# Softmax row sums in an attention kernel: adding the probability blocks in pairs, on both heads at once, before they go into the accumulator

## The chip, the cores and the metric

The kernel runs on all eight cores of one Trainium2 chip (trn2). Each core computes half of the query tokens of one of four sequences, with no exchange between cores. The metric is the device time of the slowest core in microseconds (us), from the first to the last instruction and what lies around them.

## The reference

One transformer layer, cut to what matters here:

```python
q = _rmsnorm((x @ Wq).reshape(b, s, H, DH), q_gamma)      # H=16, DH=128
k = _rmsnorm((x @ Wk).reshape(b, s, KVH, DH), k_gamma)    # KVH=4
v = (x @ Wv).reshape(b, s, KVH, DH)
scores = jnp.einsum('bqhd,bkhd->bhqk', q, k) * DH ** (-0.5)
scores = jnp.where(causal, scores, jnp.finfo(scores.dtype).min)
attn = jax.nn.softmax(scores, axis=-1)
out = jnp.einsum('bhqk,bkhd->bqhd', attn, v).reshape(b, s, H * DH) @ Wo + x
# then: x = x + out; a layernorm; a gated FFN (2048 -> 6144 -> 2048, weights rounded to fp8); residual
```

x is (4, 4096, 2048) in fp32. The softmax is computed as exp(score + bias) without a running maximum. Its denominator, the sum over all keys of the exponentials, is what the change computes in another way.

## The kernel before

**Stages.** First all keys and values of the sequence are projected and kept in SBUF (`khat`, `vtok`). Then four query chunks of 512 tokens follow, `for qc in range(NQC)` (line 465). Each has a layernorm of its queries, the attention, and the output projection (`ps<-attno,wofc`). Last comes the FFN, whose matmuls are the `fuse`, `gbuf`, `ubuf` and `dbuf` rows.

**Attention.** In a chunk, `attention(hg)` (line 660) runs for eight head groups `hg` of two heads (`hp` = 0, 1). The loop over `k` (line 679) takes one block of 128 keys per step; chunk qc has K_QC = 8, 16, 24 or 32 blocks. The first KB = 8*qc of them (0, 8, 16, 24) need no causal mask and are called interior below; the last eight are multiplied by a mask. In step k and for each head TensorE does two matmuls of 512 columns: `ps<-pbt,vtok` adds probabilities times values of block k-1 (below: AV), then `ps<-qhat,khat` makes the scores of block k (below: S). ScalarE turns the scores into probabilities, `pbt<-ps,biasB,rall` (below: exp), in bf16. VectorE multiplies by the mask where there is one.

**Buffers.** The scores have one PSUM bank per head. The probabilities live in the tile `pbt`, of three slots of 1024 columns, 512 per head: slots 0 and 1 are used in turn by even and odd k, slot 2 holds sums. `lacc` is a pair of PSUM banks (PS_L0, PS_L1), 1024 columns in fp32.

**The denominator before.** For interior blocks VectorE adds the 1024 columns of each block to `lacc` (line 747). At k = KB it copies `lacc` to slot 2 as bf16 (line 759, `v_stg`), and TensorE sums that over the partitions with a matmul against a column of ones, one per head (`lacc<-pbt,ones`), into the same banks. For masked blocks VectorE adds the two blocks of an odd/even pair, 512 columns, for each head by itself (line 739), and TensorE adds each such pair with a ones matmul (line 698 and the one for k == K_QC). Then `mk_fin` (line 778) forms the reciprocal: ScalarE takes a logarithm (`rowb<-lacc`) and an exponential (`rlrow<-rowb`), TensorE spreads the row over the partitions (`lacc<-rlrow,ones_r`), VectorE copies it (`rlB<-lacc`) and scales the output (`attno<-ps,rlB`). The part for head 0 runs at step 0 of the next group, that for head 1 at step 1.

**What sets the order.** Every engine works strictly in the order in which the code issues to it, and waits on counting semaphores: T of TensorE, V of VectorE, S of ScalarE. Each VectorE and ScalarE operation also waits for the one before it on its own engine (lines 114 and 127). While group hg runs, the work for group hg+1 is called after set steps (line 813 on): `part1`, 32 projection matmuls (`ps<-xnn,wqhg`), after step 2; `part2` and `part2b`, a chain of small operations that normalise the queries (`qsq<-qraw`, rows in `rowb`, `rBq<-ps`, `qhat<-qraw,qg_sb,rBq`), after steps 4, 6, 6, 8 in chunk 0 and 5, 7, 8, 10 in the others. Group 7 of a chunk has no such work beside it.

Exp of block k may overwrite its slot only after the readers of block k-2. For the interior that is this wait (line 719); in masked steps it waits for a pair sum of its own head:

```python
if 2 <= k <= KB + 1:
    wait("scalar", "V", v_acc[max(k - 2, 1)])
elif k >= KB + 2:
    wait("scalar", "V",
         v_pair[hp][k - 1 if k % 2 == 0 else k - 2])
```

## Time and profile before

| what | value |
|---|---|
| median of the timed runs | 6398.02 us (two runs, 6370.62 and 6425.42) |
| the profiled execution, its own time | 6349.62 us |
| its span, first to last instruction | 6347.8 us |
| the eight cores in it | 6312.2 to 6347.8 us |
| busy share of the span | TensorE 70%, VectorE 31%, ScalarE 27% |
| chain that ended last | TensorE 50%, ScalarE 18%, VectorE 15%, DMA 9%, issue 6% |

Times in rows are microseconds from the start of the span unless they are said to be ns. In the names of a row `out<-in` are the program's tiles; a matmul of 512 columns has a duration of 376 to 634 ns depending on the clock, but the next one can start earlier, since they are pipelined. L112, L124 and L132 are the helper lines that issue every matmul, every ScalarE and every VectorE operation, so rows are told apart by their tiles. PEclk is the clock granted to TensorE, 1.00 for 2.4 GHz and 0.50 for 1.2 GHz.

### The profile page before, as it was taken

To read this page: it belongs to the slowest core of one execution; us is meant where nothing else is said; L and a number is where in the kernel's file an instruction comes from. 1 tells how busy PE (TensorE), PEld (TensorE's weight loads), DVE (VectorE), ACT (ScalarE), POOL (GpSimd) and SP (SyncE) were. 2 spreads that over 40 slices of the span, in tenths; PEclk is the share of its full clock that TensorE was granted. 3 is DMA by queue.
4 is the path that set the end of the run, shared out by engine and by line. 5 is a ranking of instruction groups with operands and counts; after the bars stand their busy time and mean duration, and the time that the engine had idled before them with its cause. 6 is when DMAs were issued, how large, how long until landed. Compare 5 with 4: busy or idle time off the path is not lost.

```text
span 6347.8 us, 56064 instructions; the slowest of 8 cores (6312.2 to 6347.8 us)
## 1 busy us (share of the span) xinstructions
PE 4457.4 (70%) x16200; PEld 1547.3 (24%) x16200; DVE 1980.7 (31%) x3095; ACT 1699.4 (27%) x2511; POOL 293.9 (5%) x231
## 2 busy tenths in 40 slices
PE   4555546665666656666556666659997899999998
PEld 1111111111111211111111111224443334444443
DVE  2333324433444244444345455331113000111000
ACT  3232323312444035554145556000000000000000
POOL 0000000000000100000000000100000010000000
PEclk8666556676667767777677777779998999999999
DMA  4111021144110711101610100665667897556797
GB/s 87 53 35 45 27 47 20 20 70 57 14 20 1 105 21 14 20 1 24 89 20 7 20 1 1 78 94 38 40 40 80 76 76 55 38 37 40 47 80 69
DMA packets 670613, 271.13 MB, mean 43 GB/s; under 512 B 541286, under 2 KB 611942, under 8 KB 670318
## 3 DMA queue, kind: packets, MB, share of 16 engines
q0 software_dynamic: 598576, 147.86, 32.1%
q1 hardware_dynamic: 71742, 119.68, 7.4%
q8 instruction: 143, 2.34, 0.2%
q14 instruction: 152, 1.25, 0.1%
HBM read 532.77 MB, written 33.57 MB: 89 GB/s over the span
## 4 chain that ended last, share of the span: by engine, by line
PE 50%; ACT 18%; DVE 15%; DMA 9%; issue 6%; DVEq 1%; ACTq 1%; SPq 1%; POOLq 0%
PE ps L112 38%; PE lacc L112 12%; ACT pbt L124 10%; DMA wofc<-wo 5%; ACT xnn L124 4%; ACT rowb L124 3%; DVE pbt L132 3%; DVE rowb L132 2%; DVE xnn L132 2%; DVE lacc L132 2%; DMA dbuf<-dw 2%; DVE xtmp L132 1%; ACT rlrow L124 1%; DMA x1f<-x1s 1%; DVE rlB L132 1%
## 5 line engine op out<-in xcount | busy, mean ns | idle before, releaser
L124 ACT ACTIVATE pbt<-ps,biasB,rall 128x512 bf16<-128x512 f32 x1280 | 995.5, 778 | 774.1 <-PE ps L112 518.3
L112 PE MATMUL ps<-pbt,vtok 128*128 128x512 bf16 x1280 | 626.7, 490 | 516.4 <-ACT pbt L124 285.1
L112 PE MATMUL lacc<-fuse,dbuf 128*128 128x512 bf16 x3072 | 700.9, 392 | 121.5 <-DVE outt L132 96.6
L112 PE MATMUL ps<-xn,gbuf 128*128 128x512 bf16 x3072 | 697.2, 380 | 81.0 <-DVE xn L132 81.0
L112 PE MATMUL ps<-xn,ubuf 128*128 128x512 bf16 x3072 | 694.4, 379 | 0.0
L112 PE MATMUL ps<-qhat,khat 128*128 128x512 bf16 x1280 | 640.9, 505 | 5.8 <-DVE qhat L132 5.8
L124 ACT ACTIVATE gact<-ps,gs_sb 128x512 bf16<-128x512 f32 x192 | 131.9, 687 | 1623.0 <-PE ps L112 1623.0
L132 DVE SCALAR_TENSOR_TENSOR fuse<-ps,us_sb,gact 128x512 bf16<-128x512 f32 x192 | 144.2, 751 | 1185.2 <-PE ps L112 1185.2
L132 DVE TENSOR_TENSOR lacc<-lacc,pbt 128x1024 f32<-128x1024 f32 x336 | 414.1, 1232 | 271.5 <-ACT pbt L124 267.0
L112 PE MATMUL ps<-attno,wofc 128*128 128x512 bf16 x1024 | 302.3, 462 | 199.1 <-DMA wofc<-wo 190.6
L112 PEld LDWEIGHTS lacc<-fuse,dbuf 128*128 128x128 fp8e4 x3072 | 306.2, 100 | 516.2 <-issue 180.5
L112 PEld LDWEIGHTS ps<-pbt,vtok 128*128 128x128 bf16 x1280 | 130.9, 102 | 1181.3 <-issue 1174.5
L112 PEld LDWEIGHTS ps<-xn,gbuf 128*128 128x128 fp8e4 x3072 | 301.2, 98 | 445.9 <-issue 85.3
L112 PEld LDWEIGHTS ps<-xn,ubuf 128*128 128x128 fp8e4 x3072 | 300.6, 98 | 362.5
L112 PE MATMUL ps<-xnn,wqhg 128*128 128x512 bf16 x1024 | 273.3, 420 | 74.3 <-DVE xnn L132 74.3
L132 DVE TENSOR_TENSOR pbt<-pbt,mask_sb 128x512 bf16<-128x512 bf16 x512 | 217.7, 425 | 342.9 <-ACT pbt L124 328.2
L112 PE MATMUL ps<-xnn,wk_sb 128*128 128x512 bf16 x512 | 177.1, 476 | 148.9 <-DVE xnn L132 148.9
L132 DVE SCALAR_TENSOR_TENSOR outt<-lacc,ds_sb,x1g 128x512 f32<-128x512 f32 x64 | 48.0, 750 | 712.4 <-PE lacc L112 708.6
L124 ACT ACTIVATE rowb<-rowb,epsb 1x1 f32<-1x1 f32 (+1 forms) x80 | 30.3, 379 | 741.1 <-DVE rowb L132 741.1
L112 PE MATMUL lacc<-pbt,ones 128*1 128x512 bf16 x304 | 147.3, 499 | 90.2 <-DVE pbt L132 90.1
L112 PE MATMUL lacc<-xnn,ones 128*1 128x512 bf16 x256 | 149.6, 585 | 86.7 <-ACT xnn L124 42.5
L112 PEld LDWEIGHTS ps<-attno,wofc 128*128 128x128 bf16 x1024 | 112.8, 114 | 387.4 <-issue 321.5
(100 smaller groups left out, 2910.0 us busy)
## 6 DMA issues: line engine op xcount, KB each, us to landing
xtt<-xT SPq DMA_DIRECT2D x128, 256.0 KB, 2.9
wqhg<-wq POOLq DMA_DIRECT2D x32, 1024.0 KB, 10.1
wofc<-wo POOLq DMA_DIRECT2D x64, 512.0 KB, 10.8
gbuf<-gw POOLq DMA_DIRECT2D x48, 512.0 KB, 11.0
ubuf<-uw POOLq DMA_DIRECT2D x48, 512.0 KB, 15.2
dbuf<-dw POOLq DMA_DIRECT2D x32, 768.0 KB, 22.6
xtt<-xq SPq DMA_DIRECT2D x64, 256.0 KB, 8.2
x1s<-x1t SPq DMA_DIRECT2D x64, 256.0 KB, 7.2
```

Of the source, the lines that this page charges most:

```text
L112: eng.matmul(o, l, r, start=st, stop=sp))
L124: eng.activation(out=o, in_=i, func=f, **kw).then_inc(sem["S"], 1))
L132: getattr(eng, n)(*a, **kw).then_inc(sem["V"], 1))
```

## The change

Only the denominator in `attention` is changed. Every odd step, masked or not, VectorE adds the two blocks of the pair over all 1024 columns (both heads) into slot 2, in bf16 (`v_pair[k]`). In even steps from 2 to K_QC-2 it adds slot 2 to the fp32 accumulator `lacc` (a copy for the first pair). At step K_QC-2 it copies the accumulator as bf16 to a place that is free then: columns of `attno` that the next group will fill, or the two `rBq` tiles for group 7. TensorE takes that copy with two ones matmuls in step K_QC-1 and the last pair, still in slot 2, with one per head in step K_QC. The other ones matmuls are gone. The wait of exp is now the same in all steps: at even k for the pair sum of step k-1, at odd k for that of step k-2.

```diff
--- before.py
+++ after.py
@@ -668,8 +668,7 @@
                         s_exp = {0: {}, 1: {}}
                         t_cmb = {0: {}, 1: {}}
                         v_mask = {0: {}, 1: {}}
-                        v_pair = {0: {}, 1: {}}
-                        v_acc = {}
+                        v_pair = {}
                         inj = {}
                         for kk, fn in inject:
                             inj.setdefault(kk, []).append(fn)
@@ -695,12 +694,8 @@
                                     mm(ps[AVB[hp]][:, :],
                                        vtok[:, j * 512 + kvh * 128: j * 512 + (kvh + 1) * 128],
                                        pslot(j % 2, hp), j == 0, j == K_QC - 1)
-                                    if k >= KB + 3 and k % 2 == 1:
-                                        wait("tensor", "V", v_pair[hp][k - 2])
-                                        mm(ps[LB[hp]][0:1, :], ones1[:, :],
-                                           pslot(2, hp), KB == 0 and k == 3, False)
                                     if k == K_QC:
-                                        wait("tensor", "V", v_pair[hp][k - 1])
+                                        wait("tensor", "V", v_pair[k - 1])
                                         mm(ps[LB[hp]][0:1, :], ones1[:, :],
                                            pslot(2, hp), False, True)
                                 if k < K_QC:
@@ -716,11 +711,9 @@
                                     if k == 0:
                                         wait("scalar", f"BB{wb_}", st["bbd"])
                                         gwait("scalar", gd.get(f"pb_all{hp}"))
-                                    if 2 <= k <= KB + 1:
-                                        wait("scalar", "V", v_acc[max(k - 2, 1)])
-                                    elif k >= KB + 2:
+                                    if k >= 2:
                                         wait("scalar", "V",
-                                             v_pair[hp][k - 1 if k % 2 == 0 else k - 2])
+                                             v_pair[k - 1 if k % 2 == 0 else k - 2])
                                     s_exp[hp][k] = act(
                                         pslot(k % 2, hp), ps[SBK[hp]][:, :], AF.Exp,
                                         bias=biasB[:, wb_ * 2 + hp: wb_ * 2 + hp + 1],
@@ -736,32 +729,44 @@
                                             ALU.mult, inc=True)
                                     else:
                                         v_mask[hp][k] = None
-                                    if k % 2 == 1 and k > KB:
-                                        if not v_mask[hp][k]:
-                                            wait("vector", "S", s_exp[hp][k])
-                                        v_pair[hp][k] = vop(
-                                            "tensor_tensor", pslot(2, hp),
-                                            pslot(k % 2, hp),
-                                            pslot((k - 1) % 2, hp), ALU.add,
-                                            inc=True)
-                            if 1 <= k < KB:
-                                wait("vector", "S", s_exp[1][k])
-                                if k == 1:
-                                    v_acc[1] = vop("tensor_tensor", lacc[:, :],
-                                                   pbt[:, 0:1024], pbt[:, 1024:2048],
-                                                   ALU.add, inc=True)
+                            if k % 2 == 1 and k < K_QC:
+                                if not v_mask[1][k]:
+                                    wait("vector", "S", s_exp[1][k])
+                                v_pair[k] = vop(
+                                    "tensor_tensor", pbt[:, 2048:3072],
+                                    pbt[:, (k % 2) * 1024:(k % 2) * 1024 + 1024],
+                                    pbt[:, ((k - 1) % 2) * 1024:((k - 1) % 2) * 1024 + 1024],
+                                    ALU.add, inc=True)
+                            if k % 2 == 0 and 2 <= k <= K_QC - 2:
+                                if k == 2:
+                                    vop("tensor_copy", lacc[:, :], pbt[:, 2048:3072])
                                 else:
-                                    v_acc[k] = vop("tensor_tensor", lacc[:, :],
-                                                   lacc[:, :], pbt[:, (k % 2) * 1024:
-                                                                    (k % 2) * 1024 + 1024],
-                                                   ALU.add, inc=True)
-                            if k == KB and KB > 0:
-                                v_stg = vop("tensor_copy", pbt[:, 2048:3072], lacc[:, :],
-                                            inc=True)
+                                    vop("tensor_tensor", lacc[:, :], lacc[:, :],
+                                        pbt[:, 2048:3072], ALU.add)
+                                if k == K_QC - 2:
+                                    if hg < 7:
+                                        stg = [attno[:, (2 * hg + 2 + i) * 512:
+                                                     (2 * hg + 3 + i) * 512]
+                                               for i in range(2)]
+                                        v_stg = vop("tensor_copy",
+                                                    attno[:, (2 * hg + 2) * 512:
+                                                          (2 * hg + 4) * 512],
+                                                    lacc[:, :], inc=True)
+                                    else:
+                                        stg = [rBq[0][:, :], rBq[1][:, :]]
+                                        gwait("vector", gd.get("rBq0"))
+                                        gwait("vector", gd.get("rBq1"))
+                                        vop("tensor_copy", stg[0], lacc[:, 0:512])
+                                        v_stg = vop("tensor_copy", stg[1],
+                                                    lacc[:, 512:1024], inc=True)
+                            if k == K_QC - 1:
                                 wait("tensor", "V", v_stg)
-                                mm(ps[LB[0]][0:1, :], ones1[:, :], pslot(2, 0), True, False)
-                                mm(ps[LB[1]][0:1, :], ones1[:, :], pslot(2, 1), True, False)
-                                tinc()
+                                mm(ps[LB[0]][0:1, :], ones1[:, :], stg[0], True, False)
+                                mm(ps[LB[1]][0:1, :], ones1[:, :], stg[1], True, False)
+                                t_row = tinc()
+                                if hg == 7:
+                                    gd["rBq0"] = ("T", t_row)
+                                    gd["rBq1"] = ("T", t_row)
                             for fn in inj.get(k, ()):
                                 fn()
                         for fns in prei.values():
```

**VectorE, the end of the last head group of chunk 3.** `lacc` is the accumulator, `pbt,mask_sb` the mask, `pbt<-pbt` a pair sum. Before, from the last interior steps on:

```order
L132 TENSOR_TENSOR lacc<-lacc,pbt 128x1024 x22
L132 TENSOR_TENSOR pbt<-pbt,mask_sb 128x512 x2
L132 CAST pbt<-lacc 128x1024
L132 TENSOR_TENSOR pbt<-pbt,mask_sb 128x512
L132 TENSOR_TENSOR pbt<-pbt 128x512
L132 TENSOR_TENSOR pbt<-pbt,mask_sb 128x512
L132 TENSOR_TENSOR pbt<-pbt 128x512
L132 TENSOR_TENSOR pbt<-pbt,mask_sb 128x512 x3
```

Now, in the group before it, from the last interior steps on:

```order
L132 TENSOR_TENSOR pbt<-pbt 128x1024
L132 TENSOR_TENSOR lacc<-lacc,pbt 128x1024
L132 TENSOR_TENSOR pbt<-pbt 128x1024
L132 TENSOR_TENSOR pbt<-pbt,mask_sb 128x512 x2
L132 TENSOR_TENSOR lacc<-lacc,pbt 128x1024
L132 TENSOR_TENSOR pbt<-pbt,mask_sb 128x512 x2
L132 TENSOR_TENSOR pbt<-pbt 128x1024
```

and the end of the same group, from step K_QC-2 on (`attno<-lacc` is the cast of the accumulator, `rlB<-lacc` already belongs to the reciprocal):

```order
L132 TENSOR_TENSOR pbt<-pbt,mask_sb 128x512 x2
L132 TENSOR_TENSOR lacc<-lacc,pbt 128x1024
L132 CAST attno<-lacc 128x1024
L132 TENSOR_TENSOR pbt<-pbt,mask_sb 128x512 x2
L132 TENSOR_TENSOR pbt<-pbt 128x1024
L132 COPY rlB<-lacc 128x512
```

The run of 22 accumulations is now a pair sum and an accumulation in turn, accumulations also stand between the masks, and the cast has moved from the first masked step to just ahead of the last one.

**TensorE, the masked steps of a group of chunk 3.** `pbt,vtok` is AV, `qhat,khat` is S, `lacc<-...,ones` a ones matmul. Before, at the first masked step:

```order
L112 MATMUL ps<-pbt,vtok 128x512
L112 MATMUL ps<-qhat,khat 128x512
L112 MATMUL lacc<-pbt,ones 1x512 x2
L112 MATMUL ps<-pbt,vtok 128x512
L112 MATMUL ps<-qhat,khat 128x512
```

and three steps on, where a pair sum is taken up (this comes three times in a group):

```order
L112 MATMUL ps<-pbt,vtok 128x512
L112 MATMUL lacc<-pbt,ones 1x512
L112 MATMUL ps<-qhat,khat 128x512
L112 MATMUL ps<-pbt,vtok 128x512
L112 MATMUL lacc<-pbt,ones 1x512
L112 MATMUL ps<-qhat,khat 128x512
```

Now, from step K_QC-1 on:

```order
L112 MATMUL ps<-qhat,khat 128x512
L112 MATMUL lacc<-attno,ones 1x512 x2
L112 MATMUL ps<-pbt,vtok 128x512
L112 MATMUL lacc<-pbt,ones 1x512
L112 MATMUL ps<-pbt,vtok 128x512
```

The two ones matmuls of the accumulator have moved from the first masked step to the last step, and the six between AV and S in the masked steps are gone. ScalarE's order is the same in both kernels.

## Rows read from the trace of the kernel before

**Rows 1.** The page's first line.

```profile
span 6347.8 us, 56064 instructions; the slowest of 8 cores (6312.2 to 6347.8 us)
```

**Rows 2.** Groups with shapes kept apart: busy us, mean ns | idle before, releasers.

```profile
L124 ACT ACTIVATE pbt<-ps,biasB,rall 128x512 bf16<-128x512 f32 x1280 | 995.5, 778 | 774.1 <-PE ps L112 518.3 <-DVE qraw L132 59.5 <-DVE pbt L132 56.2
...
L132 DVE TENSOR_TENSOR lacc<-lacc,pbt 128x1024 f32<-128x1024 f32 x336 | 414.1, 1232 | 271.5 <-ACT pbt L124 267.0 <-DVE lacc L132 0.5 <-DVE qhat L132 0.5
...
L112 PE MATMUL lacc<-pbt,ones 128*1 128x512 bf16 x304 | 147.3, 499 | 90.2 <-DVE pbt L132 90.1
...
L132 DVE TENSOR_TENSOR pbt<-pbt 128x512 bf16<-128x512 bf16 x256 | 108.8, 425 | 27.4 <-DVE pbt L132 0.9
...
L132 DVE TENSOR_TENSOR rlB<-xtt,invB 128x512 f32<-128x512 f32 x64 | 44.3, 692 | 6.6
...
L132 DVE CAST pbt<-lacc 128x1024 bf16<-128x1024 f32 x24 | 29.4, 1225 | 2.5
```

**Rows 3.** Stretches, attention of chunks 0 to 3: busy us, then PEclk, DMA, GB/s.

```profile
942.00:1305.00 363.00, 223.41 (x565) 56.02 (x566) 151.26 (x312) 141.24 (x214) 7.99 (x7) 0.60 0.15 18
...
1557.00:2078.00 521.00, 327.29 (x870) 78.81 (x870) 238.63 (x396) 250.65 (x356) 7.99 (x7) 0.70 0.11 13
...
2315.00:2975.00 660.00, 413.25 (x1127) 97.41 (x1127) 317.51 (x460) 350.17 (x483) 8.00 (x7) 0.72 0.08 10
...
3207.00:3985.00 778.00, 495.79 (x1383) 114.08 (x1383) 397.44 (x526) 450.87 (x614) 7.99 (x7) 0.76 0.07 9
```

**Rows 4.** Timeline, chunk 3, interior at 2.4 GHz: start, us, instruction [idle before <-releaser].

```profile
3353.50 9.49 ACT L124 ACTIVATE pbt<-ps,biasB,rall 128x512 bf16<-128x512 f32 x11 [0.49 <-PE ps L112]
...
3358.80 1.23 DVE L132 TENSOR_TENSOR lacc<-lacc,pbt 128x1024 f32<-128x1024 f32 x1 [0.51 <-ACT pbt L124]
3360.55 1.23 DVE L132 TENSOR_TENSOR lacc<-lacc,pbt 128x1024 f32<-128x1024 f32 x1 [0.51 <-ACT pbt L124]
...
3363.34 12.97 ACT L124 ACTIVATE pbt<-ps,biasB,rall 128x512 bf16<-128x512 f32 x15 [0.35 <-ACT pbt L124]
```

**Rows 5.** Timeline, chunk 3, steps 5 to 7, clock at 1.2 GHz from the second row.

```profile
3323.55 1.23 DVE L132 TENSOR_TENSOR lacc<-lacc,pbt 128x1024 f32<-128x1024 f32 x1 [0.51 <-ACT pbt L124]
3324.89 0.42 DVE L132 TENSOR_TENSOR qsq<-qraw 128x512 bf16<-128x512 bf16 x1
...
3331.45 1.65 ACT L124 ACTIVATE pbt<-ps,biasB,rall 128x512 bf16<-128x512 f32 x2
...
3333.59 1.65 ACT L124 ACTIVATE pbt<-ps,biasB,rall 128x512 bf16<-128x512 f32 x2 [0.49 <-PE ps L112]
```

**Rows 6.** Timeline, chunk 3, the cast at the first masked step.

```profile
3377.14 1.23 DVE L132 CAST pbt<-lacc 128x1024 bf16<-128x1024 f32 x1
3378.51 1.01 PE L112 MATMUL lacc<-pbt,ones 128*1 128x512 bf16 x2 [3.20 <-DVE pbt L132]
...
3380.70 1.65 ACT L124 ACTIVATE pbt<-ps,biasB,rall 128x512 bf16<-128x512 f32 x2 [4.38 <-PE ps L112]
```

**Rows 7.** Timeline, chunk 0, a masked step and the chain beside it.

```profile
969.60 1.65 ACT L124 ACTIVATE pbt<-ps,biasB,rall 128x512 bf16<-128x512 f32 x2
...
970.55 0.43 DVE L132 TENSOR_TENSOR pbt<-pbt,mask_sb 128x512 bf16<-128x512 bf16 x1 [0.66 <-ACT pbt L124]
...
972.34 0.78 ACT L124 ACTIVATE pbt<-ps,biasB,rall 128x512 bf16<-128x512 f32 x1 [1.09 <-PE ps L112]
...
976.53 0.43 DVE L132 TENSOR_TENSOR qsq<-qraw 128x512 bf16<-128x512 bf16 x1
```

**Rows 8.** Timeline, chunk 3, end of a head group and start of the next.

```profile
3396.57 0.78 ACT L124 ACTIVATE pbt<-ps,biasB,rall 128x512 bf16<-128x512 f32 x1 [0.81 <-PE ps L112]
...
3399.20 0.59 ACT L124 ACTIVATE rowb<-lacc 1x512 f32<-1x512 f32 x1 [0.71 <-PE lacc L112]
...
3401.70 1.65 ACT L124 ACTIVATE pbt<-ps,biasB,rall 128x512 bf16<-128x512 f32 x2 [1.20 <-PE ps L112]
```

**Rows 9.** The same view as rows 3: interior of a group, then the normalisation chain.

```profile
3356.00:3374.00 18.00, 12.00 (x41) 2.69 (x42) 12.64 (x11) 15.77 (x22) 0.00 (x0) 1.00 0.00 0
...
3324.00:3343.00 19.00, 9.59 (x21) 2.04 (x21) 8.41 (x12) 8.17 (x13) 0.00 (x0) 0.50 0.16 22
```

## The prediction

> **What bounds the kernel now.** I read the span first: 6347.8 us on the slowest core, the others within 36 us [rows 1], so one core tells the story. The change touches only the attention, so I went to the stretches of the four chunks: 363, 521, 660 and 778 us, 2322 us in all [rows 3]. No engine is full there (TensorE 62 to 64% busy, VectorE 42 to 51%, ScalarE 39 to 58%), and the granted clock averages 0.60 to 0.76. That is the picture of a chain that goes round the engines, so busy time saved is worth nothing by itself. The groups say who waits: 1280 exps of 0.78 us, with 774 us of idle time before them, mostly for TensorE [rows 2]. Then the timeline, for three kinds of step (a step is one block k for both heads; exp0 and exp1 are the exps of the two heads).
>
> *Interior at 2.4 GHz.* 11 exps take 9.49 us, one per 0.87 us [rows 4]. ScalarE is full: a step is 1.74 us, two are 3.48. VectorE's accumulation of 1.23 us comes every 1.75 us and idles 0.51 us before each [rows 4]; exp waits only for the accumulation of block k-2, done long before.
> *Interior at 1.2 GHz.* From one exp0 to the next 2.14 us [rows 5]: exp0, then AV, then S, then exp0. TensorE's latency bounds it.
> *Masked steps.* 2.74 us from exp0 to exp0 at 1.2 GHz [rows 7]: exp, mask (starts 0.17 us after exp0 ends, 0.43 us), AV, S, exp.
>
> **The price of the new pair sum.** 1024 bf16 columns into SBUF are in no row. An fp32 add takes 692 ns for 512 columns and 1232 for 1024 [rows 2]: 540 for 512 columns and 152 fixed. The bf16 pair sum of 512 columns takes 425 [rows 2], that is 152 and 273. So 152 + 2 x 273 = 698 ns, and I take 0.70 us. Bounds: 0.43 us if width cost nothing, 1.23 us if it ran like the fp32 add of its width. The nearest row is the 512-column add of the same kind. The cast of the accumulator stays at 1.23 us [rows 2].
>
> **(a) A new wait in the interior.** At even k exp0 now waits for the pair sum of step k-1, which itself waits for exp1 of step k-1. ScalarE stands still from the end of one exp to the start of the next: 0.17 us to VectorE [rows 7], 0.70, and 0.14 to 0.15 back (an end on VectorE to a start on TensorE: 3377.14 + 1.23 to 3378.51 [rows 6]; I take the same for ScalarE). That is 1.02 us where 0.09 stood. Two steps become 3.48 + 0.93 = 4.41 us at 2.4 GHz. At 1.2 GHz they are 2.14 + 1.65 + 1.02 = 4.81. Queued behind the waiting exp0 are exp1 and both AVs and Ss of the step after; nothing else fills the hole. I expect the clock to alternate, so 1.12 us over today's 3.48. Counting: in groups with work beside them the steps up to 11 are set otherwise (below), which leaves k = 12 to KB: 3 stalls in chunk 2, 7 in chunk 3, 7 groups each; in group 7 it is k = 4 to KB: 3, 7 and 11. That is 70 + 21 = 91 stalls, 102 us. In the 21 groups with work beside them k = 4 costs 0.93 (20 us), and k = 10, a step at 1.2 GHz, 2.67 instead of 2.14 (14 groups, 7 us). The stall at k = 2 lies in front of the 32 projections, which set exp0 of step 3 either way: nothing. Sum +129.
>
> **(b) Shorter VectorE ahead of the chain.** At step 5 the squares `qsq` wait behind an accumulation (3323.55 to 3324.78, they start 0.11 us later [rows 5]); a pair sum is 0.53 shorter. The same holds at step 8. From this goes 0.1 for exp0 of step 8. 21 groups x 0.98, and 0.5 in three groups 7: -22.
>
> **(c) The cast leaves the first masked step.** exp0 of step 24 starts at 3363.34 + 13 x 0.871 = 3374.66 [rows 4], the next at 3380.70 [rows 6]: 6.04 us, where a masked step takes 2.74. What goes is 3.3 us in this group; over the others of chunks 2 and 3 I take 2.9, since the step varies by half a us with the clock. In chunk 1 the normalisation chain is called there and hides all but 0.3. 14 x 2.9 + 3 x 3.2 + 7 x 0.3: -52. What is late next there is the pair sum of (d).
>
> **(d) Masked steps of chunks 1 to 3.** Gone are six ones matmuls, about half a us for two of them at 1.2 GHz. Added: the pair sum waits for both heads. From exp0 of an odd step: exp1 0.87 later, its mask ends at 2.24, the pair sum at 3.04, exp0 of the next at 3.18 instead of 2.74. In an even step the accumulation runs from 2.34 to 3.57, and the next mask is due at 2.74 + 0.78 + 0.17 = 3.69: just hidden. Six steps: 3 x (2.74 + 3.18) = 17.8 us. Now they take 15.87 us in the group of the rows (3380.70 to 3396.57 [rows 6, 8]), which had mostly 2.4 GHz; over the groups I take 17.3. In chunk 1 the accumulation of step 10 also stands ahead of `rBq` and `qhat` and so delays the masks of step 11: 1.5 us per group. 17 x 0.45 + 7 x 1.5: +18.
>
> **(e) The cast arrives at the end.** From exp0 of step K_QC-2: masks until 2.24, accumulation until 3.57, cast until 4.90, masks of the last step until 5.96, pair sum until 6.75, last ones matmul from 6.90, its logarithm at about 7.65, so 4.9 us after the last exp0 (at 2.74). Before it is 3399.20 - 3396.57 = 2.63 us [rows 8]. Nothing hides it: exp0 of the next group stands behind the reciprocal on TensorE. 2.3 us, and 0.2 for a clock that is down: 24 x 2.5 = +60.
>
> **(f) Chunk 0.** It has no interior, and gets an accumulator that it did not need. At step 6, `qsq` started 976.53 - 972.34 = 4.19 us after exp0 [rows 7]; now accumulation and cast stand ahead of it, and it starts at 6.65: +2.46. At step 4 the accumulation costs 0.85. Pair stalls 0.86 and 0.44, the end 0.8, ones matmuls -0.6. 7 x 4.8 + 2.5 = +36.
>
> The sum: 129 - 22 - 52 + 18 + 60 + 36 = +169 us. The projections, output projection and FFN are untouched. Against the profiled execution's own 6349.6 us that is 6519. The runs shown lie at 6350, 6371 and 6425, mean 6382; carried to that it is 6551, and I forecast 6550. From the reported median of 6398 it is 2.6%. About 2%, 128 us, is what a measurement of this kernel can tell from no change.
>
> **The clock.** In the interior the clock stands at 1.00, in the stretch of the normalisation chain, where TensorE has less to do, at 0.50 [rows 9]. The changed interior has the same matmuls in 1.27 times the time. By the rows it could stay up, go down or alternate; I take the middle of both prices. Down throughout, the 91 stalls cost 1.33 each and the sum is 187 us. The Trainium skill, TensorE: Matmul & The Clock Gate, section "What's actually happening", says that the throttled state is the default and that activity releases it; by that rule the thinner interiors drop to 1.2 GHz, which is the upper price just given; the trace agrees in that the clock fell in the thin stretch.
>
> **A rule for the change.** VectorE's work in two interior steps falls from 2 x 1.23 to 0.70 + 1.23 us. The Trainium skill, VectorE: DVE Perf Modes, section on the TRN2 errata, has it that each VectorE operation pays a fixed extra and advises wide tiles; by that alone the merged adds gain. The trace has VectorE idle before each accumulation, so I give that gain nothing but (b).
>
> **Rivals.**
> *A, the forecast, with the clock alternating or down:* +150 to +190 us, 169 the likeliest. 68%.
> *B, the clock stays at 2.4 GHz:* the 91 stalls cost 0.93 (-18), six masked steps take 3 x 5.57, bound by VectorE (-25 over 24 groups), the ends 0.4 less (-10): +116 us, within 2%. For it: the interior holds 1.00 now. Against: even today's masked steps lose it. 16%.
> *C, not slower: TensorE hides the new wait.* If odd steps in the interior already took 2.67 us, the stall would lie beside S and AV. It decides at that length; the price is all of (a), leaving +40 us: no change. For it: 518 us of exp's idle time is put down to TensorE [rows 2]. Against: the rows show 1.74, and 2.14 at the low clock. 8%.
> *D, the pair sum runs at one column per cycle, 1.23 us:* some 288 pair sums lie on the path (3, 7, 11 and 15 per group, 8 groups), 0.53 more each: +322 us. The 425 ns row speaks against. 5%. At 0.43 us it would be 0.27 less each, +91.
> *E, faster by over 2%:* needs 128 us from (b), (c) and the 176 removed ones matmuls (304 to 128, 0.5 us each [rows 2]), with (a), (e) and (f) all free. 3%.
>
> **How the numbers follow.** Slower is A and D, 73%; same is B and C, 24%; faster E, 3%. The range runs from +100 on the lowest run, 6450, to +225 on the highest, 6650. It holds A, most of B and leaves out D and C.
>
> **What would show it.** Right: in the timeline of chunk 3 exps come in fours with a gap of 1.0 us released by VectorE `pbt`; two steps take 4.4 to 4.8 us; 320 pair sums of 128x1024 with a mean of 0.70 us; the stretches of chunks 0 to 3 longer by about 36, 28, 34 and 70 us; the step after 24 near 2.7 us; 4.9 us from last exp0 to the logarithm. Wrong: exps of one step per 1.74 us in even steps too, a mean clock above 0.76 in chunk 3, or another duration of the pair sum.

## The result, and the profile after

| | before | after |
|---|---|---|
| runs in the same session | 10 | 11 |
| median | 6382.74 us | 6534.28 us |
| lowest to highest | 6352.09 to 6487.64 | 6496.52 to 6815.47 |
| profiled execution, span | 6347.8 us [rows 1] | 6499.7 us |
| attention of four chunks, mean of eight cores | 2334 us | 2487 us |

The ratio after to before is 1.0199, with a 95% interval of 1.0143 to 1.0255. Some executions of every kernel here are longer on one group of four cores; ratios and readings leave those out, which is why the ratio lies below the quotient of the two medians. The forecast was 6550 us in a range of 6450 to 6650, slower. The kernel is slower by about 2%, in the range, and close to the line at which a measurement can tell it from no change.

"Attention" here and below is the time from the first exp to the last of each chunk, summed over the four chunks, read from the starts of the 1280 exps. It grew by 153 us; the span grew by 152. So all of the loss lies in the attention, and the rest of the layer stayed as it was (3998 us in the mean of the cores, 4000 before).

The page of after, its first lines and the chain that ended last:

```profile
span 6499.7 us, 55065 instructions; the slowest of 8 cores (6460.8 to 6499.7 us)
...
PE 4449.2 (68%) x15713; PEld 1528.5 (24%) x16024; DVE 2015.4 (31%) x3099; ACT 1698.0 (26%) x2511; POOL 293.7 (5%) x231
...
PE 47%; DVE 19%; ACT 19%; DMA 7%; issue 7%; DVEq 1%; ACTq 1%; SPq 1%; POOLq 0%
```

VectorE's share of the chain rose from 15% to 19% while its share of the span stayed at 31% (2015 us busy, 1981 before): it does hardly more, but more of it is waited for. Then the groups with shapes kept apart, as in [rows 2]:

```profile
L124 ACT ACTIVATE pbt<-ps,biasB,rall 128x512 bf16<-128x512 f32 x1280 | 994.6, 777 | 862.1 <-PE ps L112 436.0 <-DVE pbt L132 327.8 <-DMA biasB<-rbc 17.1
...
L132 DVE TENSOR_TENSOR lacc<-lacc,pbt 128x1024 f32<-128x1024 f32 x256 | 315.6, 1233 | 28.4 <-DVE pbt L132 2.3
...
L132 DVE TENSOR_TENSOR pbt<-pbt 128x1024 bf16<-128x1024 bf16 x320 | 221.5, 692 | 432.5 <-ACT pbt L124 418.8 <-DVE pbt L132 0.5
...
L132 DVE CAST lacc<-pbt 128x1024 f32<-128x1024 bf16 x32 | 39.3, 1228 | 3.3
...
L132 DVE CAST attno<-lacc 128x1024 bf16<-128x1024 f32 x28 | 34.3, 1224 | 2.9
```

The exps are as long as before. Their idle time for VectorE's `pbt` went from 56 to 328 us, that for TensorE fell from 518 to 436. The pair sum takes 692 ns, 320 times. This is the one new line that matters: before, the exp waited for `pbt` of VectorE almost only in masked steps.

The stretches of the four chunks, cut from the first exp to the end of the last (columns as in [rows 3]):

```profile
941.50:1361.00 419.50, 212.46 (x549) 56.43 (x560) 192.02 (x329) 150.45 (x226) 7.99 (x7) 0.61 0.14 16
1605.70:2156.20 550.50, 318.06 (x799) 73.86 (x816) 253.86 (x394) 249.93 (x354) 8.00 (x7) 0.60 0.10 12
2387.80:3074.40 686.60, 426.03 (x1050) 90.24 (x1072) 315.24 (x457) 349.35 (x482) 7.99 (x7) 0.60 0.08 10
3306.20:4141.50 835.30, 519.26 (x1301) 107.44 (x1328) 376.86 (x521) 448.81 (x610) 7.99 (x7) 0.63 0.06 8
```

Chunk 0 of before must be cut anew to compare: the first stretch of [rows 3] ends 18 us before that chunk does, so the 363 us and the total of 2322 in the prediction are 18 us short (no term rests on them). Cut like the others it reads, in the same view of before:

```profile
942.00:1323.30 381.30, 238.30 (x596) 58.55 (x596) 158.95 (x330) 150.62 (x226) 7.99 (x7) 0.60 0.14 17
```

The chunks grew by 38, 29, 27 and 57 us against these rows (by 39, 28, 24 and 62 in the mean of the cores); 36, 28, 34 and 70 were predicted. The mean clock fell from 0.70, 0.72 and 0.76 to 0.60, 0.60 and 0.63 in chunks 1 to 3. Some matmul records are missing from this trace, so TensorE's counts are not compared.

In the timeline, an interior stretch of chunk 3 (columns as in [rows 4]):

```profile
3684.58 1.23 DVE L132 TENSOR_TENSOR lacc<-lacc,pbt 128x1024 f32<-128x1024 f32 x1
3684.62 3.39 ACT L124 ACTIVATE pbt<-ps,biasB,rall 128x512 bf16<-128x512 f32 x4 [1.01 <-DVE pbt L132]
...
3688.18 0.69 DVE L132 TENSOR_TENSOR pbt<-pbt 128x1024 bf16<-128x1024 bf16 x1 [2.37 <-ACT pbt L124]
...
3688.98 1.23 DVE L132 TENSOR_TENSOR lacc<-lacc,pbt 128x1024 f32<-128x1024 f32 x1
3689.03 3.39 ACT L124 ACTIVATE pbt<-ps,biasB,rall 128x512 bf16<-128x512 f32 x4 [1.01 <-DVE pbt L132]
```

Where 11 exps stood in a row before [rows 4], they now come in fours. The last of four ends at 3688.01, the pair sum starts 0.17 later, ends at 3688.87, and the next exp starts 0.16 after that: 1.01 us of hole. From 3684.62 to 3689.03 two steps take 4.41 us, where they took 3.48. VectorE itself is idle 2.37 us in those 4.41.

The end of a head group, chunk 3, same view:

```profile
3727.17 1.23 DVE L132 TENSOR_TENSOR lacc<-lacc,pbt 128x1024 f32<-128x1024 f32 x1
...
3727.57 1.65 ACT L124 ACTIVATE pbt<-ps,biasB,rall 128x512 bf16<-128x512 f32 x2 [1.09 <-PE ps L112]
...
3728.51 1.22 DVE L132 CAST attno<-lacc 128x1024 bf16<-128x1024 f32 x1
3729.84 0.95 DVE L132 TENSOR_TENSOR pbt<-pbt,mask_sb 128x512 bf16<-128x512 bf16 x2
...
3730.89 0.69 DVE L132 TENSOR_TENSOR pbt<-pbt 128x1024 bf16<-128x1024 bf16 x1
...
3732.52 0.59 ACT L124 ACTIVATE rowb<-lacc 1x512 f32<-1x512 f32 x1 [3.31 <-PE lacc L112]
...
3735.54 1.65 ACT L124 ACTIVATE pbt<-ps,biasB,rall 128x512 bf16<-128x512 f32 x2 [1.71 <-PE ps L112]
```

The accumulation, the cast, two masks and the pair sum stand in a row on VectorE. The first mask could start at 3728.52 (exp0 ends 0.78 after 3727.57, and 0.17 to VectorE), but stands behind the cast until 3729.84. From the last exp0 to the logarithm it is 4.95 us (2.63 in [rows 8]), and 7.97 to the next group's first exp (5.13).

Last, the windows of this kernel, interior and then masked steps, to set beside [rows 9]:

```profile
3680.00:3704.00 24.00, 13.97 (x41) 2.75 (x43) 10.64 (x11) 16.91 (x22) 0.00 (x0) 0.86 0.00 0
3710.00:3728.00 18.00, 11.28 (x25) 1.63 (x24) 11.08 (x19) 9.53 (x13) 0.00 (x0) 0.50 0.00 0
```

The granted clock is 0.86 over that interior (1.00 in [rows 9]) and 1.2 GHz throughout the masked steps. That interior is one of the faster ones. Here is one of chunk 2, steps 12 to 16, in the same view:

```profile
2614.90:2624.50 9.60, 7.53 (x17) 1.09 (x16) 3.77 (x4) 6.21 (x9) 0.00 (x0) 0.50 0.01 2
```

Read in this way for every group of this core, the interior stands at 0.50 to 0.89 in chunk 2 and at 0.72 to 0.88 in chunk 3 (0.89 to 1.00 before); the masked steps stand at 0.50 to 0.54 (0.59 to 0.96 before).

### The profile page after: what moved, and what is told of

Same layout as the page of the kernel before. It is cut to its first block, busy times and chain, and to the rows that moved or that the text cites. A ratio compares the mean times of both kernels' runs of the same rounds, so it can differ in the third digit from the quotient of the medians.

```text
span 6499.7 us, 55065 instructions; the slowest of 8 cores (6460.8 to 6499.7 us)
## 1 busy us (share of the span) xinstructions
PE 4449.2 (68%) x15713; PEld 1528.5 (24%) x16024; DVE 2015.4 (31%) x3099; ACT 1698.0 (26%) x2511; POOL 293.7 (5%) x231
## 4 chain that ended last, share of the span: by engine, by line
PE 47%; DVE 19%; ACT 19%; DMA 7%; issue 7%; DVEq 1%; ACTq 1%; SPq 1%; POOLq 0%
PE ps L112 35%; PE lacc L112 12%; ACT pbt L124 11%; DVE pbt L132 5%; DMA wofc<-wo 4%; ACT xnn L124 3%; ACT rowb L124 3%; DVE lacc L132 3%; DVE rowb L132 2%; DVE xnn L132 2%; DVE xtmp L132 1%; ACT rlrow L124 1%; DMA x1f<-x1s 1%; DVE rlB L132 1%; DVE outt L132 1%
## 5 line engine op out<-in xcount | busy, mean ns | idle before, releaser
L112 PE MATMUL ps<-pbt,vtok 128*128 128x512 bf16 x1237 | 667.8, 540 | 619.9 <-ACT pbt L124 319.3
L112 PE MATMUL ps<-qhat,khat 128*128 128x512 bf16 x1268 | 715.5, 569 | 33.4 <-DVE pbt L132 12.5
L132 DVE TENSOR_TENSOR pbt<-pbt 128x1024 bf16<-128x1024 bf16 x320 | 221.5, 692 | 432.5 <-ACT pbt L124 418.8
L132 DVE TENSOR_TENSOR lacc<-lacc,pbt 128x1024 f32<-128x1024 f32 x256 | 315.6, 1233 | 28.4 <-DVE pbt L132 2.3
```

Source lines behind the costliest of these rows:

```text
L112: eng.matmul(o, l, r, start=st, stop=sp))
L132: getattr(eng, n)(*a, **kw).then_inc(sem["V"], 1))
```

## The experiments

Two theories. The one of the prediction: the loss is latency, in three places: a hole at each even step because two slots leave no room (a), the cast in the last step (e), and an accumulator in chunk 0 that wasn't needed (f). The rivals: VectorE simply has more to do; or the lower clock of TensorE, which the holes bring, is what costs. The diffs are against the changed kernel, cut to their core, except for the last, which is against the kernel before.

### A third slot

With three slots of probabilities in turn, exp of block k overwrites block k-3, so it never needs the pair sum of step k-1. All VectorE operations stay.

```diff
-                                    if k >= 2:
+                                    if k >= 3:
                                         wait("scalar", "V",
-                                             v_pair[k - 1 if k % 2 == 0 else k - 2])
+                                             v_pair[k - 3 if k % 2 == 0 else k - 2])
                                     s_exp[hp][k] = act(
-                                        pslot(k % 2, hp), ps[SBK[hp]][:, :], AF.Exp,
+                                        pslot(k % 3, hp), ps[SBK[hp]][:, :], AF.Exp,
...
-                                    "tensor_tensor", pbt[:, 2048:3072],
-                                    pbt[:, (k % 2) * 1024:(k % 2) * 1024 + 1024],
-                                    pbt[:, ((k - 1) % 2) * 1024:((k - 1) % 2) * 1024 + 1024],
+                                    "tensor_tensor", pbt[:, 3072:4096],
+                                    pbt[:, (k % 3) * 1024:(k % 3) * 1024 + 1024],
+                                    pbt[:, ((k - 1) % 3) * 1024:((k - 1) % 3) * 1024 + 1024],
```

Expected:

> The changed kernel with a third slot for probabilities (slots taken k mod 3, the sum in a fourth), so that exp of an even step waits for the pair sum of step k-3 and no longer for that of step k-1. The second x1t buffer shares minvB's memory to make room. Theory (the added time is ScalarE standing still for the pair sum in even steps): even interior steps of chunks 1 to 3 go from 2.66 us to 1.74 (2.4 GHz) or 2.14 (1.2 GHz), even masked steps from 3.19 to 2.74; about 112 us in the interiors, 40 in the masked steps, together -150 us against the changed kernel, a profile near 6350. The end of a group stays at 7.97 us. Rival 1 (VectorE's work itself is the cost, since the pair sums and accumulations are the same): less than 30 us. Rival 2 (the lower clock is the cost and stays down): interior steps at 2.14 us, some 60 us less than the theory gives back.

Measured: span 6329.2 us on the slowest core, 171 less than after, of which 151 in the attention (150 expected). The ratio to before is 0.9974 (0.9956 to 0.9992). The exps' group and the timeline of an interior stretch of chunk 3:

```profile
L124 ACT ACTIVATE pbt<-ps,biasB,rall 128x512 bf16<-128x512 f32 x1280 | 995.0, 777 | 707.3 <-PE ps L112 521.5 <-DVE pbt L132 73.6 <-DMA biasB<-rbc 17.1
```

```profile
3575.88 6.87 ACT L124 ACTIVATE pbt<-ps,biasB,rall 128x512 bf16<-128x512 f32 x8
3576.82 0.69 DVE L132 TENSOR_TENSOR pbt<-pbt 128x1024 bf16<-128x1024 bf16 x1 [1.46 <-ACT pbt L124]
3577.62 1.23 DVE L132 TENSOR_TENSOR lacc<-lacc,pbt 128x1024 f32<-128x1024 f32 x1
3580.31 0.69 DVE L132 TENSOR_TENSOR pbt<-pbt 128x1024 bf16<-128x1024 bf16 x1 [1.46 <-ACT pbt L124]
```

Idle time for `pbt` is 74 us instead of 328. The pair sum still stands there with its 0.69 us, but the exps run on over it, eight in a row: a step is 1.74 us again. Against before, the terms come out as (a) -3 us, (b) -19, (c) -61, (d) -7, (e) +59, (f) +28, with 7 us more in the first steps of a group: +5 in all, where the attention itself is +2 (2336 us; terms read one by one sum to 2 or 3 us more). So the whole of (a) and of (d) is the missing slot, and the rival "VectorE has more to do" falls, since it does the same here (2016 us busy, 2015 in after). The clock came back with the slot (interiors of chunks 2 and 3 at 0.80 to 1.00 on the slowest core), so this experiment by itself does not part the hole from the lower clock; the one that holds the clock up, below, does. What the change took away (b, c) is just eaten up by its end (e) and chunk 0 (f).

### The interior of before, the masked steps of after

```diff
-                                    if k >= 2:
+                                    if 2 <= k <= KB + 1:
+                                        wait("scalar", "V", v_acc[max(k - 2, 1)])
+                                    elif k >= 2:
...
+                            if 1 <= k < KB:
+                                wait("vector", "S", s_exp[1][k])
...
+                                    v_acc[k] = vop("tensor_tensor", lacc[:, :],
+                                                   lacc[:, :], pbt[:, (k % 2) * 1024:
+                                                                    (k % 2) * 1024 + 1024],
+                                                   ALU.add, inc=True)
-                            if k % 2 == 1 and k < K_QC:
+                            if k % 2 == 1 and KB < k < K_QC:
```

Expected:

> The changed kernel with the interior of before (one accumulation per block, exp waits for that of block k-2); masked steps, cast near the end and chunk 0 as in the change. Theory: terms (c), (d), (e), (f) without (a) and (b): interior even steps 1.74 us, chunk 0 as in the changed kernel (+39 us against before), the step after KB near 2.7, the end 7.97; +62 us against before, a profile near 6410. Rival (the ends and chunk 0 cost little, all comes from the interior): near 6350, as before. Rival (the clock, not the wait, makes the interior slow, and masked steps bring it down): interior steps of 2.14 us and a time near 6450.

Measured on cores 0 to 3 of an execution of 6716.87 us, whose spans were 6383.5 to 6411.0 us; there is no ratio. The execution that can be compared whole took 6462.46 us, where 6410 was expected, on one core of it; its cores 0 to 3 took 6377.2 to 6399.5. The attention of cores 0 to 3 is 2409 us, +75 on before, 13 more than expected: (a) +4, (b) 0, (c) -56, (d) +23, (e) +58, (f) +40, and 8 in the first steps. What masked steps and chunk 0 cost is thus nearly what after shows for them, and (a) and (b) go away together with the interior pairs. The rival that puts everything down to the interior falls; so does the one that has the masked steps pull the interior down to 2.14 us a step, since (a) is only +4.

### The masked steps of before, the interior of after

```diff
+                                    if k >= KB + 3 and k % 2 == 1:
+                                        wait("tensor", "V", v_pm[hp][k - 2])
+                                        mm(ps[LB[hp]][0:1, :], ones1[:, :],
+                                           pslot(2, hp), KB == 0 and k == 3, False)
...
-                            if k % 2 == 1 and k < K_QC:
-                                if not v_mask[1][k]:
-                                    wait("vector", "S", s_exp[1][k])
+                            if k % 2 == 1 and k < KB:
+                                wait("vector", "S", s_exp[1][k])
...
-                            if k % 2 == 0 and 2 <= k <= K_QC - 2:
+                            if k % 2 == 0 and 2 <= k <= KB:
...
+                            if k == KB and KB > 0:
+                                v_stg = vop("tensor_copy", pbt[:, 2048:3072], lacc[:, :],
+                                            inc=True)
```

Expected:

> The changed kernel with the masked steps of before (pair sums per head, ones matmuls, the cast at k = KB, chunk 0 wholly as before); only the interior has the wide pair sum. Theory: (a) and (b) alone, +90 to +107 us against before, a profile of 6440 to 6455; even interior steps 2.66 us, chunk 0 at 379 us as before, ends at 5.1 us. Together with old_interior the two should add up to the +152 of the whole change within 20 us. Rival (TensorE hides the wait): 6330 to 6350, even steps under 2.2 us.

Measured: span 6480.2 us, ratio 1.0192 (1.0146 to 1.0238), attention 2464, +130. (a) and (b) are 111 - 17 = +94, within the expected 90 to 107. (e) and (f) are gone, 0.6 and 0.7. But the total missed by some 30 us, because (c), which should have been nothing, is +32. The timeline of a first masked step of chunk 3, matmuls of AV and S left out:

```profile
3661.02 1.65 ACT L124 ACTIVATE pbt<-ps,biasB,rall 128x512 bf16<-128x512 f32 x2 [1.01 <-DVE pbt L132]
...
3662.32 0.95 DVE L132 TENSOR_TENSOR pbt<-pbt,mask_sb 128x512 bf16<-128x512 bf16 x2 [1.45 <-ACT pbt L124]
3663.38 1.23 DVE L132 TENSOR_TENSOR lacc<-lacc,pbt 128x1024 f32<-128x1024 f32 x1
3664.72 1.23 DVE L132 CAST pbt<-lacc 128x1024 bf16<-128x1024 f32 x1
3666.09 1.01 PE L112 MATMUL lacc<-pbt,ones 128*1 128x512 bf16 x2 [4.92 <-DVE pbt L132]
...
3668.27 0.78 ACT L124 ACTIVATE pbt<-ps,biasB,rall 128x512 bf16<-128x512 f32 x1 [5.60 <-PE ps L112]
```

Before, the last accumulation was done in step KB-1 and only the cast stood in step KB. With pairs the accumulation of the last interior pair is due in step KB too, so cast and ones matmuls come 1.3 us later, and TensorE holds S behind them: exp0 to exp0 is 7.25 us. The two halves of the change don't add up (75 + 130 against 153). 32 us of that is this place, about 10 the first steps of the groups; the rest is spread.

### The pair sum twice

```diff
+                                vop("tensor_tensor", pbt[:, 2048:3072],
+                                    pbt[:, (k % 2) * 1024:(k % 2) * 1024 + 1024],
+                                    pbt[:, ((k - 1) % 2) * 1024:((k - 1) % 2) * 1024 + 1024],
+                                    ALU.add)
                                 v_pair[k] = vop(
```

Expected:

> The changed kernel with every pair sum issued twice (the same result), 0.69 us and 0.10 us between them. Theory (the pair sums lie on the path, some 288 of the 320): +0.80 us in every even step, even interior steps 3.46 us, masked 3.99, in all +200 to +230 us against the changed kernel, near 6715. Rival (VectorE has idle time in which it hides, as its 31% busy share suggests): under +40 us.

Measured: span 6756.5 us, one run of 6758.39: +257 on after; attention +245, more than the 200 to 230 expected. Timeline, interior of chunk 3:

```profile
3887.30 3.40 ACT L124 ACTIVATE pbt<-ps,biasB,rall 128x512 bf16<-128x512 f32 x4 [1.81 <-DVE pbt L132]
...
3890.87 1.49 DVE L132 TENSOR_TENSOR pbt<-pbt 128x1024 bf16<-128x1024 bf16 x2 [2.38 <-ACT pbt L124]
...
3892.50 1.65 ACT L124 ACTIVATE pbt<-ps,biasB,rall 128x512 bf16<-128x512 f32 x2 [1.81 <-DVE pbt L132]
```

The hole grew from 1.01 to 1.81 us, by the whole 0.80 us of the second sum (0.69 and the step to it). The 245 us are some 306 holes of 0.80 for 320 pair sums: on the whole, little hides a pair sum. But 306 is an average. The 91 stalls grew by 0.93 each, more than the sum, the masked steps by 0.82, the ends by 0.81; the pair sums of step 1 in the 21 groups with work beside them grew by nothing to speak of (2 us in all), since the projections that follow set the next exp0 either way, as the prediction had it for k = 2. Rival C (TensorE hides the wait) falls.

### A short end

The accumulator takes one pair less, so that the cast stands right behind the masks of step K_QC-2 with no accumulation ahead of it. The pair left out goes to TensorE from slot 2, and the last pair is summed for each head by itself.

```diff
+                                        if k == K_QC - 1:
+                                            v_last[hp] = vop(
+                                                "tensor_tensor", pslot((k - 1) % 2, hp),
+                                                pslot(k % 2, hp),
+                                                pslot((k - 1) % 2, hp), ALU.add,
+                                                inc=True)
...
-                            if k % 2 == 0 and 2 <= k <= K_QC - 2:
+                            if k % 2 == 0 and 2 <= k <= K_QC - 4:
...
+                            if k == K_QC - 1:
+                                wait("tensor", "V", v_pair[k - 2])
+                                mm(ps[LB[0]][0:1, :], ones1[:, :], pslot(2, 0), False, False)
+                                mm(ps[LB[1]][0:1, :], ones1[:, :], pslot(2, 1), False, False)
```

Expected:

> The changed kernel with the last accumulation left out: the cast is made in step K_QC-2 without it, and the last two pairs go to ones matmuls, the last one per head. Theory (e): the end of a group goes from 7.97 us to about 6.9, the step 6 to 7 of chunk 0 from 13.7 to 12.4 us, in all -35 us against the changed kernel, near 6465. Rival (TensorE's own work sets the end, now two ones matmuls more): 7.97 us or longer, 6500 or more.

Measured, on one execution: span 6439.3 us, 60 less than after; attention -42. The time from last exp0 to next exp fell from 7.9 to 6.1 us in the mean (5.6 to 6.6), (e) from +57 to +19, (f) from +40 to +24. The place is as expected, the gain a little larger. So 1.8 of the 2.7 us of an end are the accumulation ahead of the cast and the last sum over both heads; the cast, which still stands there, cannot be more than the 0.9 that is left.

### The clock held up

Two matmuls of 512 columns more in each odd step from 11 on, of operands already there, into PSUM banks that nobody reads; their products are used for nothing.

```diff
+                            if k % 2 == 1 and 11 <= k < K_QC - 1:
...
+                                for i in range(2):
+                                    mm(ps[spare[i]][:, :],
+                                       khat[:, kvh * S + k * 128: kvh * S + (k + 1) * 128],
+                                       qhat[wb_][:, i * 512:(i + 1) * 512], True, True)
```

Expected:

> The changed kernel with two matmuls of 512 columns more after every odd step from 11 on, whose results nobody reads, to keep TensorE busy while ScalarE waits for the pair sum. Theory (the clock adds a second, smaller cost to the wait): granted clock of the interiors of chunks 2 and 3 near 1.00 and in masked steps mostly 1.00, odd interior steps 1.74 instead of up to 2.14, even ones unchanged at 2.66, six masked steps 16.7 instead of 17.9, -20 to -45 us against the changed kernel, near 6465. Rival (the clock costs nothing here, or the two matmuls stand in the way): 6500 or more.

Measured, on one execution: attention 2468, 19 less than after, just short of what was expected. The whole time didn't follow: the span of the slowest core was 6524.7 us, 25 more, and the mean of the eight cores 6486.7 beside 6484.5. Outside the attention this execution took 21 us more in the mean; on the slowest core the FFN took 2180 us, on the others 2135 to 2161. Whether the extra matmuls or chance did that isn't known; by the whole time it is the rival's "6500 or more" that came in, and only the attention shows the gain. Its windows, interior and masked, at the same places as above:

```profile
3680.00:3704.00 24.00, 17.27 (x56) 4.59 (x54) 10.38 (x11) 17.10 (x22) 0.00 (x0) 0.86 0.00 1
3710.00:3728.00 18.00, 9.70 (x30) 2.25 (x30) 11.28 (x19) 10.12 (x14) 0.00 (x0) 0.88 0.00 1
```

The masked steps of this group now run at 0.88 and not 0.50, its interior at 0.86 as in after. Over the groups of chunks 2 and 3 on this core the interiors stand at 0.69 to 0.98 and the masked steps at 0.69 to 0.95. That bought 9 us in the masked steps and 7 in the 91 stalls of the interior, against (a) and (d) of 132 us together. So the clock is a second, small cost. How small exactly is not settled: the extra matmuls also stand in TensorE's queue and take something back, and the clock was not up throughout.

### A third slot, a short end, and the old way in chunk 0

```diff
+                                    if qc == 0 and k >= 3 and k % 2 == 1:
+                                        wait("tensor", "V", v_pm[hp][k - 2])
+                                        mm(ps[LB[hp]][0:1, :], ones1[:, :],
+                                           pslot(3, hp), k == 3, False)
...
+                                    elif k >= 3:
+                                        wait("scalar", "V",
+                                             v_pair[k - 3 if k % 2 == 0 else k - 2])
...
+                            if qc > 0 and k == K_QC - 3:
...
+                                    v_stg = vop("tensor_copy",
+                                                attno[:, (2 * hg + 2) * 512:
+                                                      (2 * hg + 4) * 512],
+                                                lacc[:, :], inc=True)
```

Expected:

> Three slots as before it; the accumulator takes only the pairs up to block K_QC-5, its cast is made in step K_QC-3, the last two pairs are summed by ones matmuls (the very last one per head, in place over block K_QC-2), and chunk 0 has its order of before. Theory: the profile of three_slots, 6329 us, less 27 in chunk 0 (406 to 379) and less about 2.5 us for each of 24 ends (7.97 to about 5.4): near 6245 us, ratio to before 0.983 to 0.987, faster than both kernels. Rival (the ends are bound by something other than the accumulation and cast ahead of the last masks, such as the clock): ends stay above 7 us, 6300 us or more.

Measured: span 6251.9 us (near 6245 expected), with no ratio; attention 2262, 72 less than before: (a) -2, (b) -18, (c) -61, (d) +13, (e) +2, (f) 0, first steps -3. The end of a head group of chunk 3 in its timeline:

```profile
3536.48 1.23 DVE L132 CAST attno<-lacc 128x1024 bf16<-128x1024 f32 x1
...
3537.81 0.69 DVE L132 TENSOR_TENSOR pbt<-pbt 128x1024 bf16<-128x1024 bf16 x1
...
3540.68 1.65 ACT L124 ACTIVATE pbt<-ps,biasB,rall 128x512 bf16<-128x512 f32 x2 [2.16 <-PE ps L112]
...
3543.52 0.59 ACT L124 ACTIVATE rowb<-lacc 1x512 f32<-1x512 f32 x1 [1.19 <-PE lacc L112]
...
3546.02 1.65 ACT L124 ACTIVATE pbt<-ps,biasB,rall 128x512 bf16<-128x512 f32 x2 [1.20 <-PE ps L112]
```

The cast starts 4.2 us ahead of the last exp0, the logarithm comes 2.84 us after that exp0 and the next exp 5.34, where after has 4.95 and 7.97. The cast is not free: the exp0 at 3540.68 starts 3.81 us after the one before it, since the masks of that step stand behind the cast and the pair sum. Steps like this are the +13 in (d). The same kernel once more, for an interval:

> The kernel best once more, for its ratio. Theory: 0.983 to 0.987 of before, profile within 10 us of 6252.

Measured: ratio to before 0.984 (0.9782 to 0.9899), lowest run 6253.66; attention 2261, as the first time. In its profile the span is 6294.4, because the FFN of cores 0 and 1 took 2176 and 2191 us. This version is faster than before and after; the interval is clear of no change, but it reaches to both sides of the 2% line. Of the 96 us of span in its first execution, 72 lie in the attention; the rest lies outside of what was edited and is not explained.

### The third slot alone, in the kernel before

```diff
-                                    if 2 <= k <= KB + 1:
-                                        wait("scalar", "V", v_acc[max(k - 2, 1)])
-                                    elif k >= KB + 2:
+                                    if 3 <= k <= KB + 2:
+                                        wait("scalar", "V", v_acc[max(k - 3, 1)])
+                                    elif k >= KB + 3:
                                         wait("scalar", "V",
-                                             v_pair[hp][k - 1 if k % 2 == 0 else k - 2])
+                                             v_pair[hp][k - 3 if k % 2 == 0 else k - 2])
```

Expected:

> The kernel before with the third probability slot alone (no wide pair sum, no accumulation in the masked steps). Theory (before the change no wait of exp for a sum was on the path, the interior step is ScalarE's own 1.74 us): interior steps unchanged, masked steps as before within 0.1 us each, 0 to -15 us against before, ratio 0.997 to 1.0, so that the gain of best comes from the moved casts and the pair sums, given the third slot. Rival (the third slot itself is the gain): -50 us or more, ratio under 0.993.

Measured: lowest run 6353.74 us beside 6347.51 of before, spans 6318.1 to 6351.9, attention +1. The exps' idle time is 776.0 us, 774.1 in [rows 2]. The slot by itself brings nothing; what the version above gains comes from (c) and (b), the work that the change moved, once the slot removes the hole.

## Why the prediction was right

Its own terms, against the mean of the eight cores from the starts of the exps (the first steps of the three groups 7 are counted in (a)):

| term | predicted | measured |
|---|---|---|
| (a) wait in the interior | +129 | +108 |
| (b) shorter VectorE ahead of the chain | -22 | -17 |
| (c) cast leaves the first masked step | -52 | -57 |
| (d) masked steps | +18 | +24 |
| (e) cast at the end | +60 | +57 |
| (f) chunk 0 | +36 | +40 |
| sum | +169 | +155 |

*The pair sum.* Priced 0.70 us from the 512-column row and a fixed part; measured 692 ns. *The hole.* Priced 1.02 us; 1.01 in the rows. The latencies between engines that made it up (0.17 and 0.14 to 0.15) held to 0.02.

*(a)* is the term that was mis-sized. The 91 stalls cost 85 us, 0.93 each, and not 1.12; k = 4, 5, 10 and 11 cost 23 (27 predicted). 1.12 was the middle of 0.93 (clock at 2.4 GHz) and 1.33 (at 1.2). Both prices hold for their two steps: 4.41 us in the rows at 2.4 GHz, and 2.14 + 2.66 = 4.80 in the stretch of chunk 2 at 0.50. What was wrong is the weight. The step into an even block takes 2.66 us at either level, and in the mean it went from 1.81 to 2.70; only the step into an odd block gets longer with the low clock, and in the mean it went from 1.81 to 1.88. On the slowest core of after, 37 of these 52 steps in chunk 3 still took 1.74 us, 44 of 52 before, so the low price was mostly the one to take, and the 3.48 us that it was set against was itself 3.62 in the mean. The reading that "the clock alternates" was right by the rows (0.50 to 0.89), but an average clock is no price: what counts is at which level the matmuls on the chain run. Rival B was thus right in its price for the interior, but not in its condition, since the clock did not stay up, and wrong for the masked steps, which stood at 0.50.

*(b)* and *(c)* came out as steps of the argument, -74 predicted together and -74 measured (in chunk 1 block 8 is the place of both, and is counted in (c) above). The first masked step of chunks 2 and 3 takes 2.6 us (5.6 before), where the prediction had "near 2.7".

*(d)* Odd steps 3.19 (3.18 predicted), even ones 2.74. The six steps take 18.0 us a group in chunks 2 and 3 after, 17.8 predicted; before, it is 17.5 and 17.0, where 17.3 was taken, which is right in the mean. The miss of 6 us lies for the most part in the new steps, 0.2 us a group; the rest is a difference of 0.5 us that was entered as 0.45, and chunk 1 (1.7 a group, 1.5 predicted).

*(e)* 4.95 us to the logarithm, 4.9 predicted. The price per end was low (2.5; from last exp0 to next exp it is 2.7 more in the mean), but it was counted 24 times, and only 21 of these ends are followed by a group of the same chunk; the other three lie behind a chunk's last exp. Two errors that nearly cancel; that the term came out at 57 for 60 is luck to that extent.

*(f)* At step 6 the squares start 6.66 us after exp0, 6.65 predicted; the +40 is 4 over.

The span of the profiled executions grew by 152 us, so the sum was 14 to 17 us too high. Term by term it was 29 too high in (a), (c) and (e) and 15 too low in (b), (d) and (f): the chain of waits was right, and that the errors cancel to half is luck.

*On the clock.* The rows first: the granted clock of an interior fell from 1.00 to 0.86 in one group of chunk 3 and to 0.50 in one of chunk 2, and that of the masked steps is 0.50. The Trainium skill, TensorE: Matmul & The Clock Gate, section "What's actually happening", has the throttled state as the default, out of which activity brings the chip; from it the prediction had that the thinner interiors drop to 1.2 GHz. The trace agrees for the masked steps (0.50 to 0.54). Of the interiors in chunks 2 and 3 on the slowest core only two stood at 0.50 throughout, the other 14 between 0.63 and 0.89.

*On wide tiles.* VectorE's busy time over the kernel went from 1981 to 2015 us, and the exps waited 272 us more for it. The Trainium skill, VectorE: DVE Perf Modes, section on the TRN2 errata, has it that a fixed extra is paid once by one large tile and once by each of many small ones. The trace agrees: 692 ns for 1024 columns, twice 425 for 2 x 512. That is a saving of VectorE's own time; here the engine idled, and what counted was who waits for the operation. The run with the third slot has the same wide sums and is level with before.

## What to carry to other kernels

When a ring has two buffers and a consumer starts to read both at once, the producer must wait for that consumer in the same step; count that hole (both hand-overs and the whole operation) once per pair, whatever the engines' busy shares are. Merging work of an engine that idles buys only what stands behind it in its queue (here (b), 17 us), so look at where each operation is put in an in-order queue: the cast with its ones matmuls cost 3 us at the first masked step of a long chunk (5.6 against 2.6); behind an accumulation at the end of the group the two cost most of 2.7, and the cast without the accumulation at most 0.9; two steps before the end it cost some 0.8, an estimate from (d) of the version with the third slot and the short end, 20 us over the third slot alone, by 24 groups, which no run isolates. Before giving up a change that adds a wait, try one more buffer: here it turned 2% slower into even, and with the cast moved and chunk 0 left as it was into 1.6% faster.

## What was not expected of the hardware

- Doubling the pair sum cost 0.80 us each (0.69 and 0.11 to reach the next operation of the same engine) in masked steps and ends as much as in the interior (0.82, 0.81 and 0.93 a time). Only those of step 1, ahead of the projections, were hidden (21 sums, 2 us in all).
- Raising the clock of the masked steps from 0.50 to 0.69 or more in chunks 2 and 3, with extra matmuls, was worth 9 us over all of them. Here, where each of these steps waits for VectorE, TensorE's clock hardly counted.
- The FFN, which no edit touches, took 2129 to 2162 us on nearly all cores of all the kernels (cores 4 to 7 of the second experiment aside), but 2180 on one core of one run and 2176 and 2191 on two of another. All that lies outside the attention took 3976 to 4018 us in the mean of eight cores from one kernel to another. A span compared on one core can be off by 40 us for this alone; the attention, summed by itself, repeated within 1 us (2262 and 2261). Its cause was not looked into.
- In three experiments (the third slot, the interior of before, the short end) the first steps of a head group, which hold the projections, were 7 to 8 us longer in all than before. After, they were not (0.4), and in the version with both the third slot and the short end they were 3 shorter. That stays open.
